# Attention scores from two-part stacks on two row halves of TensorE, in place of three-part bfloat16 stacks

## The edit

q and k are cut into two float32r parts (the write rounds), in place of three bfloat16 parts. Three part pairs of 16 columns with a mask row and a maximum row in each block of 4 give 64 rows per head, so that two heads lie in one stack on rows 0 to 63 and 64 to 127. The rows for mask and maxima have a stride, so the stacks are first filled with zeros, on VectorE and GpSimd. The DMAs into the stacks are issued for each block of 8 heads by itself. The maximum products of two heads, or of one head and the score product of another on the other row half, are issued alternately; the score products of the first five steps are issued twice. Up to 14 heads use four PSUM banks for the maxima. The inputs' and weights' tops are written directly with rounding (no bit cut ahead), q and k of the first sequence are summed in an order that begins with the tops, four filling products are gone, and the split of the maxima is done after the transpose. The exponentials and the softmax of the blend weights are placed later.

```diff
--- before.py
+++ after.py
...
-PARTS = ((0, 0), (0, 1), (1, 0), (1, 1), (0, 2), (2, 0))
-MASK_ROW = DH * len(PARTS)
-TOP_ROW = MASK_ROW + 1
-NPARTS = 3
-DVE_TAUS, DVE_LOG, DVE_SOFT, DVE_EXP, DVE_BLEND, DVE_NEAR, DVE_DONE = 2, 3, 7, 9, 11, 12, 13
-ACT_EXP = 7
-POOL_VALUES, POOL_PADS, POOL_ROWS, POOL_FAR, POOL_PREPARED, POOL_BLEND = 6, 8, 10, 13, 16, 17
+HALF = P // 2
+PARTS = ((0, 0), (0, 1), (1, 0))
+STEP = len(PARTS) + 1
+MASK_ROW, TOP_ROW = STEP - 1, 2 * STEP - 1
+NPARTS = 2
+QUADS = H // NB // 2
+TOPS = 2 * NPARTS * QUADS
+TOP_COLS = 72
...
+ALONE = 5
...
+        four = [m_bank[0], s_bank[1], s_bank[0], m_bank[1]]
+        uses += [(f"m{n % H}", n // H, four[n % 4] if n in FOUR else m_bank[n % 2], (max_ready, n // H, n % H + 1))
+                 for n in range(B * H)]
...
-        def stack_parts(eng, b, part, stack, ready, done, side, parts=range(NPARTS)):
-            for n in parts:
-                wait(eng, ready[n], b, 1 if n else NB)
-                for at, pairs in enumerate(PARTS):
-                    if pairs[side] == n:
-                        eng.dma_start(stack[b][at:MASK_ROW:len(PARTS), :, :], part[b][n]).then_inc(done[b], 16)
+            same_rows(eng, k_stack[b], masks, mask_rows[2 * b:2 * b + 2, :], mask_stacked[b])
+        def stack_part(eng, b, e, part, stack, n, ready, done, side):
+            wait(eng, ready, b, e + 1)
+            for at, pairs in enumerate(PARTS):
+                if pairs[side] == n:
+                    eng.dma_start(stack[b][at:P:STEP, :, e, :].bitcast(F32), part[b][n][:, e, :].bitcast(F32))\
+                        .then_inc(done[e][b], 16)
...
+            sp_eng.wait_ge(set_dve, DVE_ZEROED)
+            sp_eng.wait_ge(set_pool, POOL_ZEROED)
             constant_rows(sp_eng, 0)
-            stack_parts(sp_eng, 0, q_part, q_stack, (q_high, q_mid, q_low), q_stacked, 0, (0, 1))
-            stack_parts(sp_eng, 0, k_part, k_stack, (k_high, k_mid, k_low), k_stacked, 1, (1,))
-            stack_parts(sp_eng, 0, q_part, q_stack, (q_high, q_mid, q_low), q_stacked, 0, (2,))
-            stack_parts(sp_eng, 0, k_part, k_stack, (k_high, k_mid, k_low), k_stacked, 1, (2,))
+            sp_eng.wait_ge(set_pool, POOL_ROWS)
+            masked_rows(sp_eng, 0)
+            for e in range(NB):
+                for n in range(NPARTS):
+                    q_into_stack(sp_eng, 0, e, n)
+                for n in range(NPARTS):
+                    k_into_stack(sp_eng, 0, e, n)
+            sp_eng.wait_ge(set_pool, POOL_ZEROED_K)
+            constant_rows(sp_eng, 1)
+            masked_rows(sp_eng, 1)
             for name, dst in loads_rest[:5]:
                 load(dst, name, loaded_rest)
-            stack_parts(sp_eng, 1, q_part, q_stack, (q_high, q_mid, q_low), q_stacked, 0)
-            stack_parts(sp_eng, 1, k_part, k_stack, (k_high, k_mid, k_low), k_stacked, 1)
+            for e in range(NB):
+                for n in range(NPARTS):
+                    q_into_stack(sp_eng, 1, e, n)
+                for n in range(NPARTS):
+                    k_into_stack(sp_eng, 1, e, n)
             sp_eng.wait_ge(max_stacked[0][0], 16)
             for name, dst in loads_rest[5:]:
                 load(dst, name, loaded_rest)
             for b, e in ((0, 1), (1, 0), (1, 1)):
-                wait(sp_eng, top_t_ready, b, e + 1)
+                wait(sp_eng, top_chain, b, 4 * e + 4)
...
+            def by_parts(name, done, b, weights, rows, order, each_block):
+                n = TX if b == 0 else T
+                for es in ((0, 1),) if b == 0 else ((0,), (1,)):
+                    for i, (w, r, needs) in enumerate(order):
+                        for need in needs:
+                            pe.wait_ge(need, 1)
+                        for e in es:
+                            if b == 0:
+                                dst = (bank_of[f"{name}{e}", b] if i else bank(f"{name}{e}", b))[:, 0:TX]
+                            else:
+                                dst = (bank_of[name, b] if i or e else bank(name, b))[:, T * e:T * e + T]
+                            for k in range(NB):
+                                last = mm(dst, weights[w][:, k, blk(e)], rows[r][:, k, 0:n], start=(i == 0 and k == 0),
+                                          stop=(i == len(order) - 1 and k == NB - 1))
+                            if i == len(order) - 1 and (each_block or e == NB - 1):
+                                last.then_inc(done.sem, 1)
...
             def k_of(b):
-                pe.wait_ge(x_copied[b], 1)
-                pe.wait_ge(x_rested[b], 1)
-                by_block("k", pe_k, b, wk_parts, x_parts[b], True)
-            def ks_of(b, es=range(NB), ks=range(NB)):
-                by_block("ks", pe_ks, b, wk_parts, x2_parts[b], False, es, ks)
+                first = (x_copied[b],) if b else (wk_copied, x_copied[b])
+                by_parts("k", pe_k, b, wk_parts, x_parts[b],
+                         ((0, 0, first), (1, 0, (wk_rested,)), (0, 1, (x_rested[b],))), True)
...
             def max_scores(b, h):
+                if h % 8 == 0:
+                    pe.wait_ge(q_stacked[h // 8][b], 16 * len(PARTS))
+                    pe.wait_ge(k_stacked[h // 8][b], 16 * len(PARTS))
                 if h == 0:
-                    pe.wait_ge(q_stacked[b], 16 * len(PARTS))
-                    pe.wait_ge(k_stacked[b], 16 * (len(PARTS) if b else len(PARTS) - NPARTS))
-                    pe.wait_ge(k_high_stacked, 16 * NPARTS)
                     pe.wait_ge(mask_stacked[b], 16)
-                    pe.wait_ge(stack_consts[b], 32)
+                    pe.wait_ge(const_stacked[b], 32)
                 dst = bank(f"m{h}", b)
-                rows = slice(0, MASK_ROW + 1)
-                for t in range(NB):
-                    last = mm(dst[:, T * t:T * t + T], q_stack[b][rows, slot(h), blk(t)], k_stack[b][rows, slot(h), :],
+                rows = slice(half_of(h), half_of(h) + HALF)
+                q, e = place(h)
+                def one(t):
+                    return mm(dst[:, T * t:T * t + T], q_stack[b][rows, q, e, blk(t)], k_stack[b][rows, q, e, :],
                               start=True, stop=True)
-                last.then_inc(pe_max.sem, 1)
+                return one, pe_max.sem
             def top_rows(b, e):
-                wait(pe, top_chain, b, 6 * e + 6)
+                wait(pe, top_chain, b, 4 * e + 2)
                 dst = bank(f"top{e}", b)
                 for t in range(NB):
-                    last = tr(dst[0:TOP_PADS * H // 2, P // 2 * t:P // 2 * t + P // 2].bitcast(BF16),
-                              top_part[b][:, t, e, :, :].rearrange("p r h -> p (r h)"), ident_b[:, :])
+                    last = tr(dst[0:TOP_COLS, blk(t)], top[b][:, e, t, :], ident[:, :])
                 last.then_inc(pe_top.sem, 1)
...
                 dst = bank(f"a{h}", b)
-                rows = slice(0, TOP_ROW + NPARTS)
-                for k in range(NB):
-                    last = mm(dst[:, T * k:T * k + T], k_stack[b][rows, slot(h), blk(k)], q_stack[b][rows, slot(h), :],
+                rows = slice(half_of(h), half_of(h) + HALF)
+                q, e = place(h)
+                def one(k):
+                    return mm(dst[:, T * k:T * k + T], k_stack[b][rows, q, e, blk(k)], q_stack[b][rows, q, e, :],
                               start=True, stop=True)
-                last.then_inc(pe_score.sem, 1)
+                return one, pe_score.sem
+            def again(product):
+                for n in range(NB):
+                    product[0](n)
+            def side_by_side(*products):
+                for n in range(NB):
+                    for one, done in products:
+                        last = one(n)
+                        if n == NB - 1:
+                            last.then_inc(done, 1)
...
             pe.wait_ge(set_dve, 1)
             for _ in range(WARM):
                 keep_warm(o_bank[1])
-            pe.wait_ge(x2_cut[0], 1)
-            for _ in range(3):
+            pe.wait_ge(x2_in[0], 16)
+            for _ in range(2):
                 keep_warm(o_bank[1])
-            pe.wait_ge(wq_copied, 1)
-            pe.wait_ge(wq_rested, 1)
             q_of(0)
-            pe.wait_ge(wk_copied, 1)
-            pe.wait_ge(wk_rested, 1)
             k_of(0)
             ks_of(0)
-            for _ in range(2):
-                keep_warm(m_bank[1])
             q_of(1)
-            for _ in range(2):
-                keep_warm(m_bank[1])
             k_of(1)
-            pe.wait_ge(loaded_ident, 48)
+            pe.wait_ge(loaded_ident, 32)
             self_of(0)
             ks_of(1)
@@ -674,29 +710,36 @@
                            20: [lambda: top_rows(1, 1)], 21: [blend_rows], 22: [lambda: sums_natural(0)],
                            25: [lambda: attended(0)], 27: [lambda: attention_out(0)],
                            29: [lambda: hidden(0)]}
-            for n in range(B * H + LAG):
-                if n >= LAG:
-                    s = n - LAG
```

(171 more changed lines are left out.)

274 lines of the change are left out of this document (102 added, 172 removed).

## The program it belongs to

```python
# layer 0, for each sequence: l1 = l2 = 256, 16 heads of 16 columns, float32
query = seq2 + b_self                       # seq2 = fside, seq1 = x
key   = concat([seq1 + b_prev, seq2 + b_self])
value = concat([seq1, seq2])
q, k, v = query @ Wq + bq, key @ Wk + bk, value @ Wv + bv      # split into heads
score_prev = q @ k[:l1].T * SCALE           # masked beyond seq_len with -inf
score_self = (q * k[l1:]).sum(-1) * SCALE
weights = softmax(concat([score_prev, score_self]))
attn = weights[:l1] @ v[:l1] + weights[l1] * v[l1:]
x = x + attn @ Wo + bo
# layer 1: gates, four-wave causal averages with 16 time constants, blend, output product, layer norm
x = x + L1(x)
```

## Where the time went without the edit

| | |
|---|---|
| median of 3 runs (lowest, highest) | 108.37 us (108.16, 109.69) |
| profiled execution, its own time | 109.44 us |
| its span on the slowest core (core 4), all cores | 107.6 us, 106.1 to 107.6 us |
| granted TensorE clock of core 4 (others) | 0.971 (0.989 to 1.0) |
| PE busy | 94.9 us (88%) |
| DVE busy | 77.8 us (72%) |
| ACT busy | 51.9 us (48%) |
| POOL busy | 46.4 us (43%) |
| 32 maxima on DVE (L1016) | 20.1 us, idle before them 2.3 us |
| 64 maximum products (L483) | 12.4 us |
| 64 score products (L503) | 11.7 us in two groups |

### One profiled run, no edit

The page is one execution under the profiler, slowest core; times in us unless marked ns, Lnnn a source line. Parts: engine busy times, 40 slices in busy tenths (PEclk is TensorE's granted clock), DMA queues, the critical chain, the costliest instruction groups (busy, mean ns, idle before and its releaser), DMA issues.

```text
span 107.6 us, 1931 instructions; the slowest of 8 cores (106.1 to 107.6 us)
## 1 busy us (share of the span) xinstructions
PE 94.9 (88%) x667; PEld 72.4 (67%) x667; DVE 77.8 (72%) x184; ACT 51.9 (48%) x108; POOL 46.4 (43%) x69
## 2 busy tenths in 40 slices
PE   4968499999999799998999999999999999999900
PEld 1315498898878454553656659978888978898700
DVE  2474869689999969965495991838993386827991
ACT  4955484994124867977766629381031302031200
POOL 5878715449700030002399900072658728440220
PEclk9999859999999999999999999999999999999995
DMA  0897488997770830000000000000000000000022
GB/s 12 173 247 245 126 174 249 261 187 229 212 208 29 289 112 3 0 5 0 11 0 0 3 6 0 0 0 0 0 0 0 0 9 0 0 0 0 0 97 97
DMA packets 7188, 8.03 MB, mean 75 GB/s; under 512 B 1554, under 2 KB 5413, under 8 KB 7179
## 3 DMA queue, kind: packets, MB, share of 16 engines
q1 hardware_dynamic: 6800, 7.45, 25.5%
q0 software_dynamic: 352, 0.45, 1.4%
q10 hardware_dynamic: 27, 0.01, 0.0%
HBM read 4.11 MB, written 0.52 MB: 43 GB/s over the span
## 4 chain that ended last, share of the span: by engine, by line
PE 48%; DVE 23%; issue 9%; DMA 7%; POOL 6%; SPq 2%; ACT 1%; POOLq 1%; DVEq 0%
DVE row_max L1016 12%; DMA xt<-in_xt 7%; PE o_bank L516 6%; PE s_bank L399 5%; PE o_bank L399 4%; POOL qk_room L1399 4%; PE m_bank L483 4%; PE x_bank L390 3%; PE m_bank L567 3%; PE o_bank L390 3%; PE s_bank L503 3%; DVE qf L1075 2%; PE o_bank L539 2%; PE x_bank L539 2%; PE s_bank L610 2%
## 5 line engine op out<-in xcount | busy, mean ns | idle before, releaser
L1016 DVE TENSOR_REDUCE row_max<-m_bank 128x2 f32<-128x512 f32 x32 | 20.1, 683 | 2.3 <-PE m_bank L483 2.2
L798 ACT ACTIVATE probs<-s_bank 128x512 f32<-128x512 f32 x25 | 14.4, 596 | 6.3 <-PE s_bank L503 6.1
L483 PE MATMUL m_bank<-k_stack,q_stack 97*128 97x256 bf16 x64 | 12.4, 276 | 1.0 <-DVE row_max L1016 0.5
L503 PE MATMUL s_bank<-q_stack,k_stack 100*128 100x256 bf16 x50 | 9.0, 274 | 0.4 <-DMA q_stack<-top_t 0.2
L1399 POOL TENSOR_TENSOR qk_room<-qk_room 128x448 f32<-128x448 f32 (+2 forms) x6 | 5.4, 904 | 7.4 <-DVE qk_room L1118 7.2
L516 PE MATMUL o_bank<-probs,v_ones 128*32 128x256 f32 x128 | 8.6, 385 | 0.0
L428 PE MATMUL o_bank<-warm 128*128 128x512 bf16 x17 | 6.2, 533 | 2.4 <-DVE warm L1182 1.4
L1390 POOL TENSOR_TENSOR state_in<-far_in,mod_n 128x512 f32<-128x512 f32 (+1 forms) x4 | 4.1, 1056 | 9.0 <-DVE mod_n L1089 9.0
L483 PEld LDWEIGHTS m_bank<-k_stack,q_stack 97*128 97x128 bf16 x64 | 4.5, 99 | 4.0 <-DVE row_max L1016 3.0
L1399 POOL TENSOR_TENSOR qk_room<-qk_room,v_self 128x384 f32<-128x384 f32 (+3 forms) x8 | 5.8, 721 | 2.3 <-DVE v_self L1118 1.4
L1380 POOL TENSOR_TENSOR self_pv<-v_self,self_p 128x512 f32<-128x512 f32 x2 | 2.5, 1240 | 9.7 <-issue 9.7
(11 more groups left out here) (286 smaller groups left out, 279.4 us busy)
## 6 DMA issues: line engine op xcount, KB each, us to landing
q_stack<-qk_room SPq DMA_DIRECT2D x12, 128.0 KB, 3.2
k_stack<-qk_room SPq DMA_DIRECT2D x9, 128.0 KB, 2.4
x2t<-in_x2t SPq DMA_DIRECT2D x2, 258.0 KB, 6.5
xt<-in_xt SPq DMA_DIRECT2D x2, 258.0 KB, 8.2
wg<-in_wg SPq DMA_DIRECT2D x1, 512.0 KB
out<-result SPq DMA_DIRECT2D x4, 128.0 KB, 1.8
k_stack<-qk_room POOLq DMA_DIRECT2D x3, 128.0 KB, 2.7
soma_room<-in_wq SPq DMA_DIRECT2D x1, 256.0 KB, 4.3
```

The lines of the kernel that those rows point to most:

```text
L483: last = mm(dst[:, T * t:T * t + T], q_stack[b][rows, slot(h), blk(t)], k_stack[b][rows, slot(h), :], start=True, stop=True)
L503: last = mm(dst[:, T * k:T * k + T], k_stack[b][rows, slot(h), blk(k)], q_stack[b][rows, slot(h), :], start=True, stop=True)
L798: fn(probs[:, h % 8, :, :], halves(bank_of[f"a{h}", b]), ACT.Exp, scale=SCALE).then_inc(probs_ready.sem, 1)
L1016: v.reduce_max(row_max[b][:, :, h], halves(bank_of[f"m{h}", b]), AX.X).then_inc(max_ready.sem, 1)
```

## A guess before measuring

Bounds: input load, cut, rest and TensorE's projections to the first maximum, VectorE to the last, then TensorE nearly full until 73 us. -2.0 - 1.7 + 1.3 = -2.4, some 0.6 more: 108.4 - 3.0 = 105.4 us, range 102.4 to 108.3.

## Timing with the edit

New time over old: 1.094, so slower.

The changed kernel took 119.27 us (median of 4 runs, 118.86 to 120.41) against 108.5 us: 1.094 times the time before, 95% interval 1.077 to 1.111. It is slower by 10.8 us.

What follows compares the result with a forecast made beforehand.

Steps and rivals of the forecast that it cites:

- The gain in front: Before the first maximum: 2.0 us less, with some 0.6 us more likely from fewer casts on ScalarE and VectorE.
- The 1.1 us for an earlier start of TensorE: Before the first maximum: starting on the tops saves about 0.7 us; the last gating input's transfer is issued some 0.4 us earlier.
- the filling products that went: Before the first maximum: four filling products go, two of them 0.45 us on the chain, so 0.9 us less.
- The step that failed: Stretch of maxima: at least two VectorE bank waits of 0.84 us and some small split operations go, 1.7 us less.
- a side path: Stacks: sending per block assumed to keep DMAs off the path before the first maximum; late second-block maxima only in the slower case.
- The blend: After the last split of maxima: copy, split, softmax, GpSimd take some 2.7 us, so about 1.3 us returns as a stall.
- The clock: Stretch of maxima: less TensorE work lowers its clock, second block's maxima arrive late, 109.0 us; slower by over 2% 0.07.

## Looking back

### Why the kernel became slower, and why the prediction missed

The prediction said 105.4 us, faster than before. The kernel took 119.3 us against 108.5.

**The main cause** is that small results which TensorE needs in the middle of its queue arrive later, and that its granted clock falls to the lower level behind the waits. The maxima of eight heads, the top rows, go into the stack by transpose, ScalarE copy and DMA. The change puts a VectorE operation, the split, between copy and DMA, at a fixed place in VectorE's order behind several reductions. On a core at full clock (core 7) the copy of the second eight heads' top rows ended at 36.46 us, the split began at 37.71, and the product that needed it ran at 40.15, after TensorE had stood for 1.66 us. The same happened eight heads later (1.38 us), and a third wait (1.26 us) came from the blend's softmax, which was moved behind the last split. With the top rows computed two steps earlier and the blend chain put back the kernel took 111.7 us in place of 119.3: 7.6 of the 10.8 us lost. With lateness of the same sort, but more of it, put into the kernel before and nothing else of the change (ScalarE's copies of the top rows placed later, two waits of 2.45 us), that took 116.7 us in place of 108.2, and the clock fell on every core.

On core 7, which kept its clock, 4.2 us were lost: 1.6 gained ahead of the first maximum, 3.5 lost in the stretch of maxima, 1.6 from there to the blend transpose (the transpose of the blend weights on TensorE), and 0.7 behind it. The slowest core spanned 6.7 us more than core 7, most of it by the clock.

**The gain in front** was forecast as 2.0 us, with some 0.6 more likely. On a core at full clock the first maximum came 1.6 us earlier (20.25 against 21.84 us), and in part for another reason than the one given. The 1.1 us for an earlier start of TensorE did not come: the second part of k's projection waited for GpSimd, which has zero fills and the mask rows ahead of the weights' rest. It began at 11.6 us, where k's projection had begun at 11.0. What was gained came from the filling products that went, which had taken 1.6 us with the gaps behind them (13.99 to 14.80 and 16.30 to 17.08 us) and not 0.9, and from the tops' products that ran ahead of that wait. The rows that the forecast of this part was read from are those of core 4, whose clock had fallen between 12 and 17 us before the change (0.50 from 13 to 16 us); on the other seven cores the first maximum had started at 21.8 to 22.2 us, and not at 23.6.

**The step that failed** is the one that forecast 1.7 us less for the stretch of maxima: two heads on two row halves were to take TensorE less time, so that VectorE's waits for a bank would go. And the sum had no term for the place of the split, which makes the top rows late; they were named only as a side path. The stretch of maxima became 3.5 us longer, 28.4 against 24.9 us on a core at full clock: VectorE idled 3.9 us in it, before 2.1, and was busy 24.5 us, before 22.8. First, the products between the projections did not get cheaper. On TensorE's timeline after, two heads' products do start together:

```profile
21.27 0.28 PE L513 MATMUL s_bank<-k_stack,q_stack 64*128 64x256 f32 x1
21.27 0.28 PE L513 MATMUL m_bank<-k_stack,q_stack 64*128 64x256 f32 x1
...
21.70 0.28 PE L421 MATMUL x_bank<-wv_top,x_rest 128*128 128x256 f32 x1
21.82 0.28 PE L421 MATMUL x_bank<-wv_top,x_top 128*128 128x256 f32 x1
...
22.38 0.38 PE L513 MATMUL m_bank<-k_stack,q_stack 64*128 64x256 f32 x1
22.38 0.38 PE L513 MATMUL s_bank<-k_stack,q_stack 64*128 64x256 f32 x1
```

The Trainium skill, TensorE: Matmul & The Clock Gate, section Part 3: Packing small matmuls, says that several small products, each on its own tile of the array, run concurrently in it; the trace agrees, with equal starts. But the next product after such a pair started 0.21 to 0.23 us later (21.04, 21.27, 21.48), and that after a product on the full array 0.12 us later (21.70, 21.82). Two heads with their six projection products took 1.34 us (21.04 to 22.38 us), 0.67 per head. Before, a head took 0.61 us:

```profile
23.19 0.39 PE L483 MATMUL m_bank<-k_stack,q_stack 97*128 97x256 bf16 x2
...
23.80 0.40 PE L483 MATMUL m_bank<-k_stack,q_stack 97*128 97x256 bf16 x2
```

VectorE reduces a head in 0.61 us, so TensorE set the pace for the first heads, and the seventh maximum came 0.3 us later than before, counted from the first. Where pairs followed each other directly they started 0.12 us apart (45.53, 45.65, 45.77 us), so there a pair did take half the time; but TensorE then stood still for 1.38 us, waiting for the top rows.

Second, one small operation of VectorE on the first top rows took 1.05 us, where its like took 0.17, and the ninth maximum was 0.9 us late by it. A GpSimd operation ran meanwhile:

```profile
25.74 1.50 POOL L1382 TENSOR_TENSOR far_in<-far_in,consts 128x768 f32<-128x768 f32 x1 [1.02 <-ACT far_in L926]
...
26.22 1.13 DVE L1047 TENSOR_TENSOR top<-row_max,self_score 128x16 f32<-128x16 f32 x2
```

On each of the eight cores the long one ended 0.03 to 0.04 us after GpSimd's (27.26 against 27.23 us here); that the one holds the other was not tested. Third, the late top rows stopped maximum products as well, since both kinds stand in one queue. Ahead of the first wait for them the maxima were 1.7 us late (the 22nd), behind it 2.8 us (the 24th), and at the last 3.5. With the top rows two steps earlier the stretch was 27.2 to 27.3 us on the three cores at full clock, so 1.1 of the 3.5 us are shown to be theirs. Issuing the score product ahead of the maximum product, instead of alternately, changed nothing (119.2 us), and showed the waits as what they were: 1.77 and 1.41 us for the DMA of the top rows. The split itself, a 0.46 us operation on VectorE, is no added load: up to 49 us VectorE's small operations on the maxima took 4.0 us in all, the long one among them, where those of the three-part split had taken 4.5.

**The blend**, its softmax placed later, was forecast to cost 1.3 us. From the last maximum to its transpose on TensorE it took 1.6 us longer (5.0 against 3.4), so the size was about right. With the blend chain alone put back the kernel took 116.4 us, and cores near full clock 108.3 to 109.9 us where they had taken 109.6 to 110.9.

**The clock** was named as the way to the other side, together with top rows that arrive late, priced at 109.0 us with a chance of 0.07 for slower. The place was right; the size and the chance were not, and the link between the two was missed: the fall was said to come from less work on TensorE, but it came behind the waits, also in the kernel before, with its own products, once the waits were made there. The chain before the change had little room: the seventeenth score product of that kernel had already waited 0.15 us for the same DMA. On core 4 TensorE was busy 0.96 and 0.71 of 2 us in the two stretches ahead of the fall, then ran at the lower level (0.50) for most of 42 to 50 us, and again from 56 to 66 us, and spanned 117.1 us where core 7 with the full clock spanned 110.4. That is 6.7 us, of which 0.7 are its longer wait (2.33 against 1.66 us), with eight cores of which the slowest counts. With filling products at the three waits, none of which got shorter, seven of eight cores kept their clock, and the kernel took 116.4 us: that separates the clock from the waits. The Trainium skill, TensorE: Matmul & The Clock Gate, section What's actually happening, says that the lower level is the default and activity releases it. The trace agrees in that the clock fell behind the waits and came back while TensorE was working; that the lower level is the default no run here shows.

**What stays open.** With both repairs the kernel is still 3.5 us above the one before (111.7 against 108.2). Cores at full clock span 107.9 to 108.9 us against 106.2; the stretch of maxima is 27.5 us (20.65 to 48.17) against 24.9, and 2.2 of these 2.6 us are there by the 22nd maximum. The pairs' pace and the long operation beside GpSimd's account for the first 0.7 us, up to the ninth; neither was undone alone, and where the rest comes from is not shown. What lets the clock fall on some cores at 34 to 36 us, where TensorE's waits are 0.5 to 1.2 us each but follow closely, was not tried either.

### What to carry to other kernels

Where a small result goes round several engines and a DMA back into a product in the middle of TensorE's queue, count the steps that its path has ahead of the product that needs it, by the fixed order of each engine, before counting what the product saves; one more operation of 0.46 us, at a late place in VectorE's order, stood behind two waits of TensorE of 3.0 us together. Price a wait of TensorE with the lower clock behind it, on the unluckiest of eight cores: here waits of 1.3 to 2.5 us were followed by it on some cores and not on others. A pair of products on two row halves is worth something only if its spacing is less than that of two full products, and only where TensorE is what the others wait for: read both from the trace, at the place in question (here 0.22 us between projections, 0.12 us among pairs).

### What the runs showed that was not expected

- The clock can fall behind a wait of 1.7 us: on core 2 of the changed kernel it fell at 40.5 us, right behind one of 1.70. On core 7 much the same waits (1.66, 1.38, 1.26 us) brought no fall. Cores with the same program spanned 110.4 to 117.1 us in one execution, mostly by that.
- A pair of products on row halves takes 0.22 us between other products, as two bfloat16 products on the full array did (starts at 33.15, 33.37 and 33.59 us before), and 0.12 us directly behind another pair; their weight loads take 0.185 us each, those of the bfloat16 products took 0.098.
- A VectorE operation of 0.17 us took 1.04 to 1.16 us on all eight cores while GpSimd ran one of 1.50 us, and ended 0.03 to 0.04 us after it.
- Filling products that shorten nothing made the slow kernel 2.8 us faster (116.4 against 119.3 us).
